# First layer's attention: each query tile's context products in one run instead of two slices

### Which function is being tuned?

```python
x = L0_attn_x
h = _layernorm(x) * (1 + ca) + sa
# _L0_attn_ref(h, wqkv, wo):
qkv = einsum('bsh,hf->bsf', h, wqkv).reshape(b, s, 3, 16, 64)
q, k, v = qkv[:, :, 0], qkv[:, :, 1], qkv[:, :, 2]
q, k = rope_alternate(q, pos), rope_alternate(k, pos)
q = q / sqrt(64)
logits = einsum('bqhd,bkhd->bhqk', q, k)
probs = softmax(logits + causal, axis=-1)
ctx = einsum('bhqk,bkhd->bqhd', probs, v).reshape(b, s, 1024)
x = x + ga * einsum('bsf,fh->bsh', ctx, wo)
# then: a mixture of 8 experts with a shared one; the second layer's attention (16 heads of 8)
# and its expert-choice layer of 8 experts
```

### What does the change do?

The function that issues context products loses its slice number: at step 2p + 5 it waits for the context bank and for the copies of all transposed probabilities of tile p, and issues the products of all key blocks. Step 2p + 4 has none. The products, their order among themselves, and what is signalled behind the last one are the same.

```diff
-            def context(p, slice_no):
+            def context(p):
                 G, a, i = tiles[p]
-                if slice_no == (i < TPB // 2):
-                    if p >= 1:
-                        pe.wait_ge(ctx_done, p)
-                    done = turn_no["prob", U * p + U - 1, chunks[U * p] - 1] + 1
-                    for e in range(2):
-                        pe.wait_ge(evac[e], (done + 1 - e) // 2)
-                first = 0 if i < TPB // 2 else (i + 1) // U * slice_no
-                if i < TPB // 2 and slice_no == 0:
-                    return
-                for j in range(first, i + 1 if slice_no else (i + 1) // U):
+                if p >= 1:
+                    pe.wait_ge(ctx_done, p)
+                done = turn_no["prob", U * p + U - 1, chunks[U * p] - 1] + 1
+                for e in range(2):
+                    pe.wait_ge(evac[e], (done + 1 - e) // 2)
+                for j in range(i + 1):
                     for h in range(U):
                         last = pe.matmul(ctx_ps[h * HD0:(h + 1) * HD0, 0:P], V[G % 2][:, j, U * a + h, :],
                                          probT[p % 2][:, h, j * P:(j + 1) * P], start=(j == 0), stop=(j == i))
-                if slice_no == U - 1:
-                    last.then_inc(pv_done, 1)
+                last.then_inc(pv_done, 1)
...
                 if 0 <= n - TURN < ITEMS:
                     turn(n - TURN)
-                if 0 <= n - CONTEXT < ITEMS:
-                    context(*divmod(n - CONTEXT, U))
+                p = tile_at(n, CONTEXT + U - 1)
+                if p is not None:
+                    context(p)
```

### What does the profiler show before the change?

The page is one execution under the profiler, slowest core; times in us unless marked ns, Lnnn a source line. Parts: engine busy times, 40 slices in busy tenths (PEclk is TensorE's granted clock), DMA queues, the critical chain, the costliest instruction groups (busy, mean ns, idle before and its releaser), DMA issues. The chain is left out here.

```text
span 1313.5 us, 25798 instructions
## 1 busy us (share of the span) xinstructions
PE 1117.6 (85%) x9455; PEld 741.2 (56%) x9455; DVE 855.2 (65%) x1785; ACT 675.8 (51%) x1493; POOL 342.9 (26%) x362
## 2 busy tenths in 40 slices
PE   5799999999999999999968899577888888531798
PEld 4466666767767676676755787333333332231577
DVE  6787777777777777777762233679888883454243
ACT  3766666666666666665542111245776778500221
POOL 3433222222222222221013100581111111101672
PEclk9899999999999999999987999899999999755899
DMA  4101610000100100000005396112200000040342
GB/s 152 34 17 19 192 25 10 17 17 2 29 6 18 17 18 14 5 22 13 1 1 188 109 282 200 41 33 33 34 2 2 2 2 1 1 120 2 76 76 30
DMA packets 61987, 61.22 MB, mean 47 GB/s; under 512 B 17280, under 2 KB 52016, under 8 KB 61744
## 3 DMA queue, kind: packets, MB, share of 16 engines
q1 hardware_dynamic: 53776, 51.94, 14.7%
q0 software_dynamic: 4352, 5.38, 2.1%
q10 hardware_dynamic: 3744, 2.36, 0.6%
HBM read 40.51 MB, written 13.71 MB: 41 GB/s over the span
## 5 line engine op out<-in xcount | busy, mean ns | idle before, releaser
L608 DVE TENSOR_REDUCE negmax<-score 128x1 f32<-128x128 f32 (+7 forms) x256 | 192.3, 751 | 66.7 <-PE score L486 65.8
L721 ACT ACTIVATE prob<-score,negmax 128x128 f32<-128x128 f32 (+7 forms) x256 | 191.0, 746 | 47.6 <-DVE negmax L608 46.0
L1662 ACT ACTIVATE PT<-st 128x512 f32<-128x512 f32 (+3 forms) x360 | 154.9, 504 | 57.8 <-PE st L1564 55.5
L501 PE MATMUL probT_ps<-identf,prob 128*128 128x128 f32 x1152 | 175.1, 276 | 9.6 <-DVE probT L563 8.7
L526 PE MATMUL ctx_ps<-probT,V 128*64 128x128 f32 x2304 | 168.0, 281 | 1.5 <-DVE ctxT L625 1.5
L501 PEld LDWEIGHTS probT_ps<-identf,prob 128*128 128x128 f32 x1152 | 129.2, 141 | 54.8 <-issue 40.2
L1713 DVE TENSOR_REDUCE parts<-mx 128x2 f32<-128x1024 f32 (+3 forms) x160 | 137.4, 900 | 25.1 <-PE mx L1540 24.0
L563 ACT COPY probT<-probT_ps 128x128 f32<-128x128 f32 (+3 forms) x192 | 86.9, 453 | 124.5 <-PE probT_ps L501 95.0
L563 DVE COPY probT<-probT_ps 128x128 f32<-128x128 f32 (+3 forms) x192 | 112.3, 585 | 55.0 <-PE probT_ps L501 38.5
L526 PEld LDWEIGHTS ctx_ps<-probT,V 128*64 128x64 f32 x2304 | 121.8, 136 | 32.4 <-issue 26.7
L682 POOL TENSOR_TENSOR parts<-turned,parts 128x512 f16<-128x512 f32 x56 | 64.8, 1157 | 259.2 <-ACT parts L702 259.2
(11 more groups left out here) (293 smaller groups left out, 1958.5 us busy)
## 6 DMA issues: line engine op xcount, KB each, us to landing
w_expert<-stacked SPq DMA_DIRECT2D x24, 768.0 KB, 4.6
Qs<-QK SPq DMA_DIRECT2D x16, 256.0 KB, 3.8
stacked<-L_ffn_W SPq DMA_DIRECT2D x2, 2048.0 KB, 13.0
Qs<-QK SPq DMA_DIRECT2D x16, 128.0 KB, 2.5
Qs<-QK SPq DMA_DIRECT2D x32, 64.0 KB, 2.2
stacked<-L_ffn_W SPq DMA_DIRECT2D x8, 256.0 KB, 5.3
w_up<-L_ffn_w SPq DMA_DIRECT2D x8, 256.0 KB, 3.5
w_down<-L_ffn_w SPq DMA_DIRECT2D x8, 256.0 KB, 4.3
```

Source lines behind the costliest of these rows:

```text
L501: last = pe.transpose(probT_ps[q % 2][:, (j % 4) * P:(j % 4 + 1) * P], prob[m % 2][:, j * P:(j + 1) * P], c.identf[:])
L608: dve.tensor_reduce(negmax[:, m % 4:m % 4 + 1], score[m % 2][:, 0:width[m]], AX_X, ALU.max, negate=True).then_inc(maxed, 1)
L721: act.activation(prob[m % 2][:, 0:width[m]], score[m % 2][:, 0:width[m]], ACT.Exp, bias=negmax[:, m % 4:m % 4 + 1], accum_out=total[:, p % ...
L1662: act.activation(PT[e % RINGS][:, r, 0:width], score_bank(n)[:, 0:width], ACT.Exp)\
```

### How fast was the old version?

| | before |
|---|---|
| time, median of 3 (lowest to highest) | 1316.72 us (1315.86 to 1317.84) |
| time of the profiled execution | 1315.32 us |
| its span | 1313.5 us |
| TensorE products busy | 1117.6 us (85%) |
| VectorE busy | 855.2 us (65%) |
| ScalarE busy | 675.8 us (51%) |
| GpSimd busy | 342.9 us (26%) |
| from 350 to 450 us: TensorE, VectorE, ScalarE, GpSimd | 97.22, 75.25, 63.64, 25.65 us |
| granted TensorE clock from 350 to 450 us | 1.00 |

### Faster or slower?

Faster: a run takes 1.2% less time than it did.

The kernel with the change takes 1301.53 us (median of 6 runs, 1298.97 to 1307.51) against 1317.86 us before (median of 6, 1315.86 to 1321.19): a ratio of 0.988, 95% interval 0.9862 to 0.9899. That is 16.3 us less. The profiled execution took 1298.97 us.

A forecast was written before the change was run, and what follows sets the result against it. TensorE was taken to bound the first layer's attention. 64 heavy tiles at 0.245 us save 15.7 us, less 1 us for bank waits: 1316.7 - 14.7 = 1302 us, range 1295 to 1310.

The forecast's parts named there:

- TensorE bounds the attention: First layer's attention, 60 to 690 us: TensorE busy 97 to 98% from 150 to 650 us, VectorE about 75%, ScalarE about 63%.
- The product starts as the measure: Context-run boundaries in heavy tiles: 0.20 + 0.21 - 0.11 - 0.055 = 0.245 us saved per tile, times 64, 15.7 us.
- the idle weight loads only as an upper bound: Loads ahead of context runs and scores: (31.0 + 33.0) x 64 / 192 = 21.3 us saved at most.
- The allowance for denser steps: Bank waits of TensorE's denser steps in the attention: 1 us taken off the gain.
- The feared case: Narrow transposes without context work between: VectorE falls behind, TensorE waits 0.5 us per heavy tile, 32 us, 1333 us; slower 0.05.
- the slack of one exponential: Second wide score group moves about 1.0 us earlier; the exponential it needs still leaves over a microsecond of slack.

### Why was the prediction right, and where it was not?

**The main cause.** Context products use weights of 64 columns, and everything around them (scores, transposes, projections) weights of 128. Each passage from one to the other holds TensorE up. In the trace of the kernel before, the weight loads sit idle 31.0 us ahead of context runs and 33.0 us ahead of the scores behind them, 0.16 to 0.17 us at each of 192 passages either way; on the product side a context run starts 0.20 us behind the last transpose and a score 0.21 us behind the last context product, where the unbroken steps take 0.11 us and 0.055 us (a mean over pairs). The change joined two runs into one for 64 heavy query tiles, which takes away one entry and one exit each: (0.20 + 0.21 - 0.11 - 0.055) x 64 = 15.7 us. Measured: 1317.86 to 1301.53 us, 16.3 us. Two kernels tie this to the passages. With the scores left where the change put them but the run cut in two around the transposes, the time was back at 1320.89 us. With context products 128 columns wide (the second head's left out) the idle time ahead of their weight loads fell from 20.8 us to 0.1 us in the order of the change, and both steps at a run's ends fell to 0.11 us, the step between transposes. The Trainium skill says in TensorEngine Tiling (Array Packing), section Key Properties, that changing the tiling mode drains TensorE, while changing only the tile does not; this trace agrees: products that alternate between the two heads' halves inside a run follow each other every 0.055 us in the mean, and only the passages between 64 and 128 columns cost 0.09 us and more.

**TensorE bounds the attention, and the price of its gaps is paid in full.** That held. The attention's last output products start 16.7 us earlier (672.84 to 656.10), and the rest of the kernel takes as long as before (640.7 and 641.1 us). VectorE and ScalarE had room.

**The product starts as the measure, the idle weight loads only as an upper bound.** That held as well: 15.7 us from the starts against 21.3 us from the idle loads, and 16.3 us measured. Idle time ahead of the loads overstates, since part of it lies beside a product that still runs.

**The allowance for denser steps had the wrong sign.** The prediction took 1 us off the gain for waits on PSUM banks. TensorE's waits for other engines fell instead, from 12.9 to 11.8 us. With that term turned round, 15.7 + 1.1 = 16.8 us, against 16.7 us by which the attention's end moved. That the two agree to 0.1 us is in part luck, as the 1.1 us is a balance: a context run needs the one bank of context sums, out of which VectorE must first read the tile before. In the kernel before, 24 runs started late for it, 2.9 us in all, with the change one (0.1 us); the steps into the products of the values grew by 2.7 us, and smaller waits make up the rest. The feared case, in which VectorE falls behind in every heavy tile and the time rises to 1333 us, did not come: TensorE waited 7.9 us for its copies in all, 8.3 before.

**What the prediction treated as free was the place of the run.** It argued from the slack of one exponential that moving the scores was harmless, which held, but it did not ask what the context products cover. With the whole run put in the earlier of the two steps the number of passages is the same, yet the kernel took 1336.59 us, 35 us more than the change. The products then no longer stand between the products of the values and the projection that needs their bank, while ScalarE copies it out: by the starts of products, 21.2 us more ahead of the projections, most of it for this copy. Another 11.8 us come ahead of the turning of the reciprocals. In eight places, 8.0 us of these, TensorE came to the turning while VectorE still spread the reciprocals, in a copy that ran beside an instruction of GpSimd and took 0.88 to 1.18 us, where it takes 0.23 us alone. The kernel before has eight copies as long and hardly waits for them, since half of the context products stand ahead; that the overlap makes them long was not tested. The change had the good place by putting the run in the last step; counting passages alone would have forecast the same time for both.

**The price of a passage depends on its neighbour.** One figure of 0.245 us a tile fits a run between transposes and scores. Where f32 transposes follow a context run, the step behind the first of them is 0.06 us longer as well (0.166 us instead of 0.109 in 49 tiles, 0.259 instead of 0.203 in 15), which is why the kernel with two runs around the transposes was at 1320.89 us (64 x 0.305 = 19.5 us above the change; 19.4 measured) and not at the 1317 us expected of it.

### What carries over to other kernels?

When TensorE bounds a stage, count how often it passes between weights of full and of half width, and join the runs of one width; read the price from the starts of products at either side of a passage, not from the idle time of the loads. Then place the joined run where its length covers the copies that the next step of TensorE needs, and where the bank it writes to has had time to be read: the number of passages gave 16 us here, and the wrong one of two places would have cost 35.

### What did the runs show of the hardware that was not expected?

- The gap at a run's boundary belongs to the width of the weights and not to the semaphore waits: with 128-column products and the same waits the weight loads' idle time ahead of the run was 0.1 us in 128 runs, against 20.8 us with 64 columns, and the product steps at its ends were 0.11 us, against 0.20 and 0.21 us.
- The loss of a passage reaches one step past it, and how far depends on what follows: the second pair of 64-column products came 0.15 us behind the first instead of 0.10 us, the product behind the first f32 transpose 0.06 us late, the one behind the first f16 score 0.01 us late (0.226 us instead of 0.216 for scores 512 wide).
- Two 64-column products that write different halves of the partitions start 0.007 us apart, and a pair takes 0.11 us, as long as one product of 128 columns (0.112 us).
- With 128-column products the kernel with two runs took 7.2 us longer than that with one (1289.45 and 1282.29 us). In its trace 38 context runs start 0.055 us behind the end of VectorE's reading of the context bank, and each loses about 0.1 us at its first product and 0.1 us more at its second, 9.1 us in all with three long waits.
- VectorE's copy of 128x128 f32 that spreads the reciprocals took 0.23 us where no GpSimd instruction ran beside it and up to 1.18 us where one did. No run separates the two.
